# Attention weights: one DMA transpose of twelve blocks per chunk in place of two transposes of four

### What is the reference?

```python
h = group_norm(x, norm_w, norm_b)
qkv = jnp.einsum('bchw,dc->bdhw', h, qkv_w) + qkv_b[None, :, None, None]
q, k, v = jnp.split(qkv.reshape(B, 3 * C, N), 3, axis=1)        # B=4, C=128, N=4096
attn = jax.nn.softmax(jnp.einsum('bcn,bcm->bnm', q, k) * scale, axis=-1)
out = jnp.einsum('bnm,bcm->bcn', attn, v).reshape(B, C, H, W)
out = jnp.einsum('bchw,dc->bdhw', out, proj_w) + proj_b[None, :, None, None]
return x + out
```

### What was edited?

Six key tiles, not four, take the way by DMA. The high and the low half of the six tiles lie side by side in one buffer, and one DMA transpose of 128 x 1536 fp16 takes both, once the low half is done; it lands in one buffer of twelve blocks. TensorE transposes the last two tiles only, and the copies that split them shrink from 512 to 256 columns. ScalarE's high-half copy and GpSimd's subtraction grow from 512 to 768 columns. The values product begins with the two tiles from TensorE and takes the six from the DMA after them. To make room, `zeros_f16` and `offset_high` move to memory of the second layer and are filled after attention.

```diff
+KT = CH // 128
+DT = 6
+DW = 128 * DT
...
-        PHh = sb_in(l0, "probs_hi", [128, CPT, 512], F16)
-        PHl = sb_in(l0, "probs_lo", [128, CPT, 512], F16)
-        PDTh = sb_in(l0, "probsT_dma_hi", [128, CPT, 4, 128], F16)
-        PDTl = sb_in(l0, "probsT_dma_lo", [128, CPT, 4, 128], F16)
-        PTh = sb_in(l0, "probsT_hi", [128, CPT, 4, 128], F16)
-        PTl = sb_in(l0, "probsT_lo", [128, CPT, 4, 128], F16)
+        PH = sb_in(l0, "probs_split", [128, CPT, 2, DW], F16)
+        PDT = sb_in(l0, "probsT_dma", [128, CPT, 2, DT, 128], F16)
+        PTh = sb_in(l0, "probsT_hi", [128, CPT, KT - DT, 128], F16)
+        PTl = sb_in(l0, "probsT_lo", [128, CPT, KT - DT, 128], F16)
...
-                        sp.wait_ge(s["ph"], U + 1 + OPEN)
+                        sp.wait_ge(s["pl"], U + 1 + OPEN)
                         sp.wait_ge(s["av"], U - 3 + OPEN)
-                        sp.dma_start_transpose(PDTh[:, j, :, :], PHh[:, j, :]).then_inc(s_tr[j], 16)
-                        sp.wait_ge(s["pl"], U + 1 + OPEN)
-                        sp.dma_start_transpose(PDTl[:, j, :, :], PHl[:, j, :]).then_inc(s_tr[j], 16)
+                        sp.dma_start_transpose(PDT[:, j, :, :, :].rearrange("p e m q -> p (e m) q"),
+                                               PH[:, j, :, :].rearrange("p e k -> p (e k)")).then_inc(s_tr[j], 16)
...
-                    po.tensor_tensor(PHl[:, j, :], P[:, j, 0:512], PHh[:, j, :], ALU.subtract).then_inc(s["pl"], 1)
+                    po.tensor_tensor(PH[:, j, 1, :], P[:, j, 0:DW], PH[:, j, 0, :], ALU.subtract).then_inc(s["pl"], 1)
...
-                    act.wait_ge(s_tr[j], T_ * 32 + OPEN)
-                    act.activation(PHh[:, j, :], P[:, j, 0:512], ACT.Copy).then_inc(s["ph"], 1)
+                    act.wait_ge(s_tr[j], T_ * 16 + OPEN)
+                    act.activation(PH[:, j, 0, :], P[:, j, 0:DW], ACT.Copy).then_inc(s["ph"], 1)
...
-                for m in range(4):
-                    last = pe.transpose(PS[:, bank, 128 * m:128 * m + 128], P[:, j, 512 + 128 * m:512 + 128 * m + 128], ident)
+                for m in range(KT - DT):
+                    last = pe.transpose(PS[:, bank, 128 * m:128 * m + 128], P[:, j, DW + 128 * m:DW + 128 * m + 128], ident)
...
-                pe.wait_ge(s_tr[j], T_ * 32 + (32 + OPEN))
+                after(pe, "lo", U + 1)
                 after(pe, "oc", U - 1)
-                for m in range(8):
-                    if m == 4:
-                        after(pe, "lo", U + 1)
-                    th, tl = (PDTh, PDTl) if m < 4 else (PTh, PTl)
-                    th, tl = th[:, j, m % 4, :], tl[:, j, m % 4, :]
+                for n in range(KT):
+                    m = (n + DT) % KT
+                    if m == 0:
+                        pe.wait_ge(s_tr[j], T_ * 16 + (16 + OPEN))
+                    th, tl = (PTh[:, j, m - DT, :], PTl[:, j, m - DT, :]) if m >= DT else (PDT[:, j, 0, m, :], PDT[:, j, 1, m, :])
```

More of the change, by code:

```diff
@@ L108, in build @@
         SM = sb_in(ctx, "small", [128, 64], F32)
-        ZT = sb_in(ctx, "zeros_f16", [128, 768], F16)
         CNT = sb_in(ctx, "pass_counts", [1, 6], I32)
-        HIGH = sb_in(ctx, "offset_high", [128, GPI, NOFF], F32)
         ident = CN[:, K_ID:K_ID + 128]
@@ L149, in build @@
         l1a = ExitStack()
+        ZT = sb_in(l1a, "zeros_f16", [128, 768], F16)
+        HIGH = sb_in(l1a, "offset_high", [128, GPI, NOFF], F32)
         XC = sb_in(l1a, "x1_rows", [128, 4, 512], F32)
@@ L259, in _ @@
                 sp.wait_ge(s_xo[par], B * QT // 2 * 16 + OPEN)
-            sp.wait_ge(s_pz, 1)
+            sp.wait_ge(s_pz, 5)
             zeros = xt_dram.rearrange("(p a b) c -> p a (b c)", p=128, b=3)
@@ L313, in _ @@
             po.sem_inc(s_open, 1)
-            po.memset(ZT[:, :], 0.0).then_inc(s_pz, 1)
             po.memset(OW[:, :, :, :], 0.0).then_inc(s_pz, 1)
@@ L318, in _ @@
             po.memset(Vh[:, :, :, 128:129], 1.0).then_inc(s_pz, 1)
-            po.wait_ge(s_pz, 5)
+            po.wait_ge(s_pz, 4)
             after(po, "gn", 6)
@@ L340, in _ @@
             after(po, "x1", B * QT)
+            po.memset(ZT[:, :], 0.0).then_inc(s_pz, 1)
             for t in (PDh, PDl):
@@ L416, in unit @@
                     after(act, "av", U - 5)
-                    act.activation(PTh[:, (j + 2) % 4, :, :].rearrange("p m q -> p (m q)"), PS[:, 4 + j % 2, :],
+                    act.activation(PTh[:, (j + 2) % 4, :, :].rearrange("p m q -> p (m q)"), PS[:, 4 + j % 2, 0:CH - DW],
                                    ACT.Copy).then_inc(s["hi"], 1)
@@ L611, in _ @@
             link(ve.tensor_tensor(WL[:, :], WF[:, 0:W_MM], WH[:, :], ALU.subtract))
-            ve.wait_ge(s_pz, 4)
+            ve.wait_ge(s_pz, 3)
             oh = WH[:, W_OFF:W_MM].rearrange("p (k o) -> p k o", k=TAPS)
@@ L619, in _ @@
             low = CN[:, K_LO:K_SH].rearrange("p (q k) -> p q k", q=GPI)
-            link(ve.tensor_scalar(HIGH[:, :, :], low, float(HH + 1), None, ALU.add))
             ve.tensor_tensor(SM[:, 3:4], PS[:, 7, 0:1], vec(V_BP), ALU.add).then_inc(s_ws, 1)
@@ L639, in unit @@
                     k = (j + 2) % 4
-                    ve.tensor_tensor(PTl[:, k, :, :].rearrange("p m q -> p (m q)"), PS[:, 4 + j % 2, :],
+                    ve.tensor_tensor(PTl[:, k, :, :].rearrange("p m q -> p (m q)"), PS[:, 4 + j % 2, 0:CH - DW],
                                      PTh[:, k, :, :].rearrange("p m q -> p (m q)"), ALU.subtract).then_inc(s["lo"], 1)
@@ L808, in norm @@
                 l1(ve.tensor_tensor(SM[:, v0 + 5:v0 + 6], bet, SM[:, v0 + 4:v0 + 5], ALU.subtract))
+            link(ve.tensor_scalar(HIGH[:, :, :], low, float(HH + 1), None, ALU.add))
             after(ve, "bs", B * NCH)
@@ L960, in transposes @@
                 after(pe, "lo", U - 1)
-                for m in range(4):
-                    last = pe.transpose(PS[:, bank, 128 * m:128 * m + 128], P[:, j, 512 + 128 * m:512 + 128 * m + 128], ident)
+                for m in range(KT - DT):
+                    last = pe.transpose(PS[:, bank, 128 * m:128 * m + 128], P[:, j, DW + 128 * m:DW + 128 * m + 128], ident)
                 last.then_inc(s["T"], 1)
             def values(p, U, T_, j):
-                pe.wait_ge(s_tr[j], T_ * 32 + (32 + OPEN))
+                after(pe, "lo", U + 1)
                 after(pe, "oc", U - 1)
-                for m in range(8):
-                    if m == 4:
-                        after(pe, "lo", U + 1)
-                    th, tl = (PDTh, PDTl) if m < 4 else (PTh, PTl)
-                    th, tl = th[:, j, m % 4, :], tl[:, j, m % 4, :]
+                for n in range(KT):
[3 more added lines that the diff above has]
+                    th, tl = (PTh[:, j, m - DT, :], PTl[:, j, m - DT, :]) if m >= DT else (PDT[:, j, 0, m, :], PDT[:, j, 1, m, :])
                     v = 8 * j + m
                     dst = PS[:, 6 + j % 2, 0:129]
-                    pe.matmul(dst, th, Vh[:, p, v, 0:129], start=m == 0, stop=False)
+                    pe.matmul(dst, th, Vh[:, p, v, 0:129], start=n == 0, stop=False)
                     pe.matmul(dst[:, 0:128], th, Vl[:, p, v, :], start=False, stop=False)
-                    last = pe.matmul(dst, tl, Vh[:, p, v, 0:129], start=False, stop=m == 7)
+                    last = pe.matmul(dst, tl, Vh[:, p, v, 0:129], start=False, stop=n == KT - 1)
                 last.then_inc(s["av"], 1)
```

### Where does the old version spend its time?

The page is one execution under the profiler, slowest core; times in us unless marked ns, Lnnn a source line. Parts: engine busy times, 40 slices in busy tenths (PEclk is TensorE's granted clock), DMA queues, the critical chain, the costliest instruction groups (busy, mean ns, idle before and its releaser), DMA issues.

```text
span 2663.5 us, 75563 instructions
## 1 busy us (share of the span) xinstructions
PE 2492.9 (94%) x27789; PEld 1960.8 (74%) x27789; DVE 1925.3 (72%) x3815; ACT 1823.4 (68%) x2963; POOL 953.9 (36%) x939
## 2 busy tenths in 40 slices
PE   4999999999999999999999999899975999999993
PEld 2777777777777777777777777644443999999993
DVE  6778877788877788887777777522264877877775
ACT  4778777777877777877777777511264766766664
POOL 1333333333333333333333333200012666656650
PEclk9999999999999999999999999899997999999997
DMA  2545554545564545554444444543122444333336
GB/s 78 123 92 96 94 114 91 95 95 94 96 116 86 96 96 92 95 90 84 94 96 95 95 94 95 143 136 132 37 73 79 138 117 121 116 110 116 111 106 253
DMA packets 642462, 278.30 MB, mean 104 GB/s; under 512 B 565665, under 2 KB 625569, under 8 KB 633889
## 3 DMA queue, kind: packets, MB, share of 16 engines
q1 hardware_dynamic: 642208, 274.82, 44.9%
HBM read 98.76 MB, written 41.68 MB: 53 GB/s over the span
## 4 chain that ended last, share of the span: by engine, by line
PE 89%; DVE 3%; DMA 2%; issue 2%; ACT 1%; SPq 1%; POOL 0%; DVEq 0%; POOLq 0%; ACTq 0%
PE psum L937 16%; PE psum L938 16%; PE psum L939 16%; PE psum L976 9%; PE psum L978 8%; PE psum L977 8%; PE psum L962 8%; PE psum L1105 5%; PE psum L1078 1%; DMA xt_scratch<-xt_stage 1%; DMA final<-x_scratch 1%; PE psum L1007 1%; SPq L276 0%; DVE padded_hi L842 0%; DMA probsT_dma_lo<-probs_lo 0%
## 5 line engine op out<-in xcount | busy, mean ns | idle before, releaser
L328 POOL TENSOR_TENSOR probs_lo<-probs,probs_hi 128x512 f16<-128x512 f32 x512 | 593.2, 1159 | 1085.7 <-ACT probs_hi L427 1085.7
L630 DVE TENSOR_REDUCE neg_max<-psum 128x1 f32<-128x1024 f32 x512 | 627.1, 1225 | 320.8 <-PE psum L939 320.4
L424 ACT ACTIVATE probs<-psum,exp_bias 128x1024 f32<-128x1024 f32 x512 | 570.8, 1115 | 193.3 <-DVE exp_bias L632 163.1
L937 PE MATMUL psum<-k_hi,q_hi 128*128 128x512 f16 x1024 | 389.3, 380 | 5.7 <-DVE vT_lo L744 4.0
L938 PE MATMUL psum<-k_lo,q_hi 128*128 128x512 f16 x1024 | 389.6, 380 | 0.0
L939 PE MATMUL psum<-k_hi,q_lo 128*128 128x512 f16 x1024 | 389.5, 380 | 0.0
L976 PE MATMUL psum<-vT_hi,probsT_dma_hi 128*128 128x129 f16 x2048 | 374.5, 221 | 4.3 <-DMA probsT_dma_lo<-probs_lo 4.3
L417 ACT ACTIVATE probsT_hi<-psum 128x512 f16<-128x512 f32 x512 | 303.7, 593 | 103.9 <-PE psum L962 103.9
L978 PE MATMUL psum<-vT_hi,probsT_lo 128*128 128x129 f16 x2048 | 374.3, 219 | 0.0
L976 PE MATMUL psum<-vT_hi,probsT_hi 128*128 128x129 f16 x2048 | 374.2, 221 | 0.0
L977 PE MATMUL psum<-vT_lo,probsT_hi 128*128 128x128 f16 x2048 | 374.1, 218 | 0.0
(11 more groups left out here) (158 smaller groups left out, 5754.2 us busy)
## 6 DMA issues: line engine op xcount, KB each, us to landing
xt_windows<-xt_scratch SPq DMA_DIRECT2D x192, 320.0 KB
xt_scratch<-zeros_f SPq DMA_DIRECT2D x28, 576.0 KB, 4.0
x_image<-x SPq DMA_DIRECT2D x4, 2048.0 KB, 8.3
probsT_dma_hi<-probs_hi SPq DMA_TRANSPOSE x512, 2.4
probsT_dma_lo<-probs_lo SPq DMA_TRANSPOSE x512, 2.5
x_residual<-x SPq DMA_DIRECT2D x128, 64.0 KB, 2.1
x_scratch<-x_out SPq DMA_DIRECT2D x128, 64.0 KB, 1.8
x_rows<-x_scratch SPq DMA_DIRECT2D x32, 256.0 KB, 3.0
```

The source lines that it names most:

```text
L328: po.tensor_tensor(PHl[:, j, :], P[:, j, 0:512], PHh[:, j, :], ALU.subtract).then_inc(s["pl"], 1)
L424: act.activation(P[:, j, :], sc, ACT.Exp, bias=NB[:, par, j:j + 1]).then_inc(s["exp"], 1)
L630: ve.tensor_reduce(NM[:, par, j:j + 1], sc, AX.X, ALU.max, negate=True).then_inc(s["mx"], 1)
L937: pe.matmul(dst, lh, rh, start=start, stop=False)
```

### How fast was the old version?

| What | Before |
|---|---|
| Median of three executions | 2662.31 us (2656.64 to 2663.07) |
| The profiled execution: own time, span | 2665.29 us, 2663.5 us |
| TensorE matmul busy over the span | 2492.9 us (94%) |
| VectorE, ScalarE, GpSimd busy | 1925.3, 1823.4, 953.9 us (72%, 68%, 36%) |
| Granted TensorE clock, 700 to 1300 us (attention) | 1.00 |
| TensorE matmul busy, 700 to 1300 us | 599.04 of 600 us |
| Mean busy share of the 16 DMA engines, 700 to 1300 us | 0.51 |
| High-half and low-half DMA transposes: issue to landing | 2.4 and 2.5 us, 512 of each |
| GpSimd low half, 128x512 | 1159 ns each, 512 of them |

### What was expected?

The prediction took SyncE's queue to become the path in 104 rows (19 us gained), with TensorE leading in the other 24 (21 us): together 40 us, so 2622 us, range 2548 to 2700.

### Did it help?

Run time went down by 4.1%.

The changed kernel takes 2550.45 us (median of 4, 2542.49 to 2556.53) where the kernel before takes 2661.19 us (median of 4, 2656.64 to 2663.07): a ratio of 0.9585, 95% interval 0.9555 to 0.9614. The gain is 110.7 us, and the prediction had 40. It said that dropping two TensorE transposes of four in each of the 512 chunks was worth at most 113 us, and that SyncE's queue would keep most of it. The queue kept nearly nothing.

What follows compares the result with a forecast made beforehand.

Steps and rivals of the forecast that it cites:

- TensorE as the path, and its term: Attention: TensorE alone is the path; dropping two of four transposes saves 0.22 us per chunk, at most 113 us, giving 2550 us.
- The price of one transfer in SyncE's queue: SyncE's queue: fixed part 0.33 to 0.58 us, rest growing with blocks; twelve blocks hold it 2.41 to 2.91 us, 2.66 taken.
- the prediction's own sum for a row of four chunks: SyncE's queue per row: 4 x 2.66 + 1.17 + about 0.5 of gaps = 12.3 us, against TensorE's 11.6.
- The queue as a limit: SyncE's queue, held 11.0 of 12.48 us per row before, becomes the path; 0.18 us gained per row over 104 rows.
- The side terms: Attention: GpSimd's subtraction, about 1.74 us, and the later start of the transfer stay within the four-chunk buffering.
- one family of prices: Twelve-block issue at 2.41 to 2.91 us; bytes-alone rival 3.57 us, near 3020 us, and 2.91 us case (2727 us) together 0.27.

### Why was the prediction wrong?

The change gained 110.7 us because TensorE, which is the path through attention (from 100 to 1590 us it is busy for 1487.11 of 1490 us before and for 1486.04 after), makes two fp32 transposes fewer in each of 512 chunks, 0.22 us a chunk or 113 us. With those two transposes put back and all else of the change kept, the kernel took 2661.0 us, the time of before (ratio 1.0001, 0.9989 to 1.0013).

- **TensorE as the path, and its term: right.** The prediction took TensorE for the path of attention and bounded the gain from its shorter work at 113 us, which gave 2550 us. TensorE was busy for 599.04 of the 600 us from 700 to 1300 us before and for 597.87 after, and 298.20 of the 300 us from 1300 to 1600 us, where the chain of waits passes through GpSimd. The gain was 110.7 us.
- **The price of one transfer in SyncE's queue: the step that failed.** The prediction took the hold of a plain DMA (0.33 to 0.58 us) for the fixed part of a transpose's issue, and let the rest grow with the blocks, by 0.61 to 0.86 us for each four. That made 2.66 us for twelve blocks, a full queue, and 40 us of gain. Measured were 1.19 to 1.27 us for four blocks, 1.23 to 1.29 us for six, 1.23 us for eight and 1.43 us for twelve (medians): at most 0.24 us for eight blocks more. Nearly the whole price is fixed, and the plain DMA's hold was no measure of it. The 2.66 us was the author's estimate, the middle between 2.41 and 2.91 us, and no run shows it: it is 2.24 times the 1.19 us of four blocks, and the measured ratio is 1.43 / 1.19 = 1.20. No row of the kernel before had a second size to hold the estimate against. With 1.43 us the prediction's own sum for a row of four chunks (four transfers, a store and a load, and the gaps) gives 4 x 1.43 + 1.17 + 0.5 = 7.4 us of queue, well under TensorE's 11.6 us, and so the full gain.
- **The queue as a limit: right, but it counts transfers, not blocks.** Before, a row of four chunks held the queue for 11.0 us of 12.48 us; in the changed kernel, with one transfer per chunk, a row holds it for 8.2 us of 11.5 us. With the same twelve blocks in three transfers of four the kernel took 3249.55 us and TensorE waited 573 us for them; with two of six, 2611.71 us and 51.7 us of waiting.
- **Merging by itself gives almost nothing.** One transfer of eight blocks in place of two of four, with TensorE's four transposes kept, took 2654.81 us (ratio 0.9981), 5 us less. It is what lets the other step pay: of the gain of some 110 us, 48 us come when six tiles go by DMA in two transfers (2659.85 - 2611.71), and the other 61 us only when these become one (2611.71 - 2550.45).
- **The side terms: right.** The prediction held that GpSimd's longer subtraction and the later start of the transfer would not be felt. The subtraction of 768 columns takes 1644 ns (1.74 us was taken), and the transfer lands 3.7 us after its issue where a half landed after 2.4 or 2.5 us. Both fit in the four-chunk buffering: over the whole span TensorE's matmuls wait 7.7 us for the transfers, where they waited 4.3 us before.
- **The range and the chances.** The range of 2548 to 2700 us took in the result only at its lower end. The forecast of 2622 us was the middle of one family of prices, all of which grow with the blocks; its lowest, 2.41 us for twelve blocks, already gives the full gain by the prediction's own sum. A price that is nearly fixed was no case of its own and had no chance of its own, though no row spoke against it.

One thing is left open. Some transfers hold the queue for over 2 us in all these kernels: 50 of 1024 before, 41 of 512 in the changed kernel, 7 of 512 with one transfer of eight blocks, 29 of 512 with the transposes put back, 44 of 1024 with two transfers of six, 53 of 1536 with three of four. It is not a wait for their data: every transfer started 0.025 us or more after the copy or subtraction that makes its data had ended; what makes them long is not shown.

### What carries over to other kernels?

Before a transfer is costed by its size, ask what it holds its issuing queue for, and look for two sizes in the trace: here a DMA transpose of 128 x 1536 held it for 1.43 us and one of 128 x 512 for 1.19 to 1.27 us, so work was cheap to add to a transfer and dear to add as a transfer. Where an engine is full and a queue nearly so, move the work off the engine and merge the transfers in the same change, since either half alone gets less: 5 us and 48 us here, 111 us together. When a limit is close behind the path and its price is unmeasured, give a fixed price and a growing price a case each, with a time and a chance, and put the forecast on one of them.

### What did the runs show of the hardware that was not expected?

- The hold of a DMA transpose in the issuing queue is nearly independent of its size: 1.19 to 1.27 us for four blocks of 128 x 128 fp16, 1.23 us for eight, 1.43 us for twelve. Some transfers of twelve were done in 1.27 us; what sets the one or the other is open. Most transfers of twelve came after a wait (186 waits for GpSimd from 700 to 1300 us), so a queue full of them, one right behind the other, was not measured.
- The time to landing does grow: 2.4 to 2.5 us for four blocks, 2.8 us for six, 3.1 us for eight, 3.7 us for twelve (medians).
- A plain load or store of 64 KB is mostly held longer where the transfers have twelve blocks: medians of 0.89 us (loads) and 0.87 us (stores), against 0.57 us for both where they have eight. The rows show it right behind a transfer, within 0.06 us.

The first fence is from the timeline of SyncE's queue in the changed kernel, the second from the kernel with one transfer of eight blocks.

```profile
977.04 2.27 SPq L243 DMA_TRANSPOSE probsT_dma<-probs_split  x1
979.37 0.57 SPq L233 DMA_DIRECT2D x_scratch<-x_out  x1
...
990.15 0.89 SPq L233 DMA_DIRECT2D x_scratch<-x_out  x1
```

```profile
1000.75 1.23 SPq L243 DMA_TRANSPOSE probsT_dma<-probs_split  x1
1002.03 0.57 SPq L252 DMA_DIRECT2D x_residual<-x  x1
```

After a transfer that was itself held for 2.27 us the store takes 0.57 us even in the changed kernel. Over its whole trace the 205 loads and stores that start within 0.1 us behind a transfer held for 1.35 to 1.6 us are held for 0.88 us (median), and the 15 behind one held for over 2 us for 0.57 us. So part of the price of a transfer of twelve blocks seems to be passed on to the next issue when that comes at once; this is read from these holds and was not tested by itself.
